# The second batch's mask converted on GpSimd, Wo loaded later and split in chunks, and the first maxima row sent by itself

## The edit

The second batch's mask is converted by GpSimd instead of VectorE: two tiles ahead of its adds in slot 3 of group 2, two at the start of group 3, all ahead of its other work there; the maxima of that batch's first group wait tile by tile. Wo and bo are loaded once the first maxima's rows have landed, ahead of the second batch's x. ScalarE copies wo_hi in four chunks, one after each exponential of slot 2 of group 0, and GpSimd makes wo_lo in four chunks at the start of group 1. The row top_hi is sent as soon as ScalarE has made it, without waiting for top_lo. In slots with an "m" item ScalarE fills the score bank for head 2 (seed) after top_hi instead of ahead of it.

```diff
@@ -73,6 +73,7 @@
...
 MAX_BANKS = 3
+CONVERTED_FIRST = (0, 1)
...
@@ -95,7 +96,8 @@
-WEIGHTS_HI = {"q": 2, "k": 4, "v": 5, "o": 6}
+WEIGHTS_HI = {"q": 2, "k": 4, "v": 5}
+OUTPUT_WEIGHTS_AT, OUTPUT_WEIGHTS_LO_AT = (0, 0, 2), (0, 1)
 CONVERT_AT = 6
...
@@ -425,11 +427,18 @@
...
-                sp.wait_ge(split_ready, count)
-                for r, src in enumerate((top_hi, top_lo)):
+                for r, (src, ready) in enumerate(((top_hi, hi_ready), (top_lo, split_ready))):
+                    sp.wait_ge(ready, count)
                     row = 3 * DH + r
...
+            def load_output_weights():
+                sp.wait_ge(mask_ready, T)
+                sp.dma_start(staged("o"), Wo.rearrange("(c p) n -> p c n", p=P)).then_inc(w_in["o"], DMA)
+                sp.dma_start(bo_all[:, :], bass.AP(tensor=bo.tensor, offset=bo.offset,
+                                                   ap=[[0, P], [1, D]])).then_inc(bo_in, DMA)
...
@@ -445,12 +454,6 @@
...
                     stack(group, count, (parts, attn_hi)[group], first=(group == 0))
-                    if group == 0:
-                        sp.wait_ge(mask_ready, T)
-                        sp.dma_start(staged("o"), Wo.rearrange("(c p) n -> p c n", p=P)).then_inc(w_in["o"], DMA)
-            sp.dma_start(bo_all[:, :], bass.AP(tensor=bo.tensor, offset=bo.offset,
-                                               ap=[[0, P], [1, D]])).then_inc(bo_in, DMA)
...
@@ -472,6 +475,8 @@
...
                                 sp.wait_ge(mask_ready, b * T + T)
+                            if first:
+                                load_output_weights()
                             load_rows(b + 1)
...
@@ -528,6 +533,15 @@
...
+            def convert_mask(b, tiles):
+                pool.wait_ge(adj_in, b * (T * DMA) + T * DMA)
+                pool.wait_ge(max_done, b * (G * MAXIMA))
+                wait(pool, work_full, work_before(b - 1))
+                for t in tiles:
+                    pool.tensor_scalar(mask_q[:, t, :], adj_sb(b)[:, t, :], 0, MASKED, ALU.is_equal,
+                                       ALU.mult).then_inc(mask_ready, 1)
...
@@ -573,15 +587,25 @@
...
             pool.wait_ge(stack_ones, STACK_SLOTS - 1)
-            for name in "vo":
-                weights_lo(name)
+            weights_lo("v")
             pool.wait_ge(w_split["v"], 1)
+            def output_weights_lo(c):
+                pool.wait_ge(w_hi_done, WEIGHTS_HI["v"] + c + 1)
+                pool.tensor_tensor(w_lo["o"][:, c, :], staged("o")[:, c, :], w_hi["o"][:, c, :],
+                                   ALU.subtract).then_inc(w_split["o"], 1)
...
                     u = b * G + g
+                    if g == 3 and not last:
+                        convert_mask(b + 1, range(len(CONVERTED_FIRST), T))
+                    if (b, g) == OUTPUT_WEIGHTS_LO_AT:
+                        for c in range(C):
+                            output_weights_lo(c)
                     if g == 3:
...
@@ -589,6 +613,8 @@
...
                     for s in range(1, 4):
+                        if (g, s) == (2, 3) and not last:
+                            convert_mask(b + 1, CONVERTED_FIRST)
                         if not (last and g == 3):
...
@@ -645,7 +671,7 @@
...
-            weights_at = {2: "q", 4: "k", 6: "v", 16: "o"}
+            weights_at = {2: "q", 4: "k", 6: "v"}
             seen = {}
...
@@ -660,8 +686,8 @@
...
-                    act.wait_ge(split_ready, splits_before(0))
-                    for r, src in enumerate((top_hi, top_lo)):
+                    for r, (src, ready) in enumerate(((top_hi, hi_ready), (top_lo, split_ready))):
+                        act.wait_ge(ready, splits_before(0))
                         row = 3 * DH + r
...
@@ -682,10 +708,13 @@
...
+            def seed(b, g, s, j):
...
                         act.wait_ge(mask_k_ready, b * T + (s + 1))
-                    act.wait_ge(exp_done, u * SCORES + (s * HG + j + 1))
+                    act.wait_ge(exp_done, (b * G + g) * SCORES + (s * HG + j + 1))
                     act.copy(score_bank[j % 2][:, :], mask_k[:, s, :]).then_inc(score_seeded, 1)
...
@@ -728,6 +757,9 @@
...
                                 exponential(b, g, s, what)
+                                light = what == 0 and any(it[1] == "m" for it in items)
+                                if not light:
+                                    seed(b, g, s, what)
                                 if (b, g, s, what) == (B - 1, G - 1) + LAST_HI:
...
@@ -738,8 +770,13 @@
...
                                     first_reciprocal(u - 1)
+                                if (b, g, s) == OUTPUT_WEIGHTS_AT:
+                                    act.wait_ge(w_in["o"], DMA)
+                                    act.copy(w_hi["o"][:, what, :], staged("o")[:, what, :]).then_inc(w_hi_done, 1)
                             if step == "hi":
                                 item(b, g, s, *what)
+                                if what[1] == "m":
+                                    seed(b, g, s, 0)
                         if s == 0 and g != 2 and not (first and g < 2):
...
@@ -786,18 +823,17 @@
...
-            def convert_mask(b):
-                dve.wait_ge(adj_in, b * (T * DMA) + T * DMA)
-                wait(dve, max_done, b * (G * MAXIMA))
-                wait(dve, work_full, 0 if b == 0 else work_before(b - 1))
+            def convert_mask():
+                dve.wait_ge(adj_in, T * DMA)
                 for t in range(T):
-                    dve.tensor_scalar(mask_q[:, t, :], adj_sb(b)[:, t, :], 0, MASKED, ALU.is_equal,
+                    dve.tensor_scalar(mask_q[:, t, :], adj_sb(0)[:, t, :], 0, MASKED, ALU.is_equal,
                                       ALU.mult).then_inc(mask_ready, 1)
...
-                if n == 0:
+                if u == G and n % HG == 0:
+                    dve.wait_ge(mask_ready, T + n // HG + 1)
+                elif n == 0:
                     dve.wait_ge(mask_ready, batch_next * T + T)
...
@@ -896,7 +932,7 @@
...
                 if n == CONVERT_AT:
-                    convert_mask(0)
+                    convert_mask()
                 products = list(PROLOGUE_MAXIMA.get(n, ()))
...
@@ -929,8 +965,6 @@
...
                         layernorm_var(b + 1)
-                    if (g, s) == (2, 3):
-                        convert_mask(b + 1)
...
@@ -1148,7 +1182,7 @@
...
                 if kind == "o":
-                    pe.wait_ge(w_split["o"], 1)
+                    pe.wait_ge(w_split["o"], C)
                     pe.wait_ge(attn_ready, b * G)
...
```

## What the kernel has to compute

```python
h = jnp.maximum(_layernorm(x, axis=-1), 0.0)
q = heads(h @ Wq + bq)
k = heads(h @ Wk + bk)
v = heads(h @ Wv + bv)
scores = jnp.einsum('bhqd,bhkd->bhqk', q, k) * scale        # scale = 32 ** -0.5
scores = jnp.where(adj[:, None] == 0, -jnp.inf, scores)
attn = jax.nn.softmax(scores, axis=-1)
out = jnp.einsum('bhqk,bhkd->bhqd', attn, v)                 # then heads merged
return x + out @ Wo + bo
```

## Where the time went without the edit

| | |
|---|---|
| time, median of 3 runs | 260.98 us (260.68 to 261.6) |
| profiled execution, its own time | 262.22 us |
| its span, slowest core (core 5) | 260.4 us |
| spans of the 8 cores | 252.9 to 260.4 us |
| mean granted TensorE clock by core | 0.98 to 1.00 |
| busy on core 5: PE / DVE / ACT / POOL | 92% / 65% / 57% / 53% |
| chain that ended last: PE / SyncE queue / ACT / DMA / DVE | 47% / 12% / 11% / 9% / 9% |

### Profiler output for the unedited kernel

One profiled execution on the slowest core, in us unless ns is written; L12 is line 12 of the kernel. 1 busy time (PEld: TensorE's weight loads), 2 busy tenths in 40 slices (PEclk: granted clock), 3 DMA queues, 4 the chain that ended last, 5 costly groups with the idle time before them and its releaser, 6 DMA issues.

```text
span 260.4 us, 3920 instructions; the slowest of 8 cores (252.9 to 260.4 us)
## 1 busy us (share of the span) xinstructions
PE 238.8 (92%) x1227; PEld 144.0 (55%) x1227; DVE 168.0 (65%) x381; ACT 149.1 (57%) x262; POOL 138.6 (53%) x110
## 2 busy tenths in 40 slices
PE   7789996889899989988999999999987999898995
PEld 7678774564356535634556556665634465522563
DVE  2785980367678936779874076807788577677444
ACT  1555026365467646846886778476945475774630
POOL 4347300636944990599276807682698166962100
PEclk9999999599999999999999999999999999997999
DMA  7995898502700465054008200559246101110004
GB/s 153 295 317 155 173 210 192 166 0 65 179 4 0 108 145 158 0 137 110 1 0 193 55 0 0 130 120 240 81 107 142 40 0 43 43 40 0 0 3 161
DMA packets 15132, 25.82 MB, mean 99 GB/s; under 512 B 2428, under 2 KB 2696, under 8 KB 15112
## 3 DMA queue, kind: packets, MB, share of 16 engines
q1 hardware_dynamic: 15024, 25.55, 38.7%
q10 hardware_dynamic: 88, 0.02, 0.0%
HBM read 10.75 MB, written 2.10 MB: 49 GB/s over the span
## 4 chain that ended last, share of the span: by engine, by line
PE 47%; SPq 12%; ACT 11%; DMA 9%; DVE 9%; issue 8%; POOL 2%; ACTq 0%; DVEq 0%; POOLq 0%
PE work L989 14%; SPq L422 9%; PE value L1097 7%; PE score L1072 6%; PE max L1041 6%; DMA prob_sum<-in_L_gnn_Wv_dram 5%; DMA stacks<-top_lo 4%; ACT probs L683 4%; PE score L1071 4%; DVE max L805 3%; PE work L1106 2%; POOL wv_lo L559 2%; PE max L1091 2%; DVE work L837 2%; ACT recip L699 1%
## 5 line engine op out<-in xcount | busy, mean ns | idle before, releaser
L805 DVE CUSTOM_DVE_ANT_0 max<-max,mask_q 128x512 f32<-128x512 f32 x128 | 86.8, 709 | 43.9 <-PE max L1041 43.3
L683 ACT ACTIVATE probs<-score 128x512 f32<-128x512 f32 x123 | 70.4, 597 | 52.0 <-PE score L1072 48.2
L552 POOL TENSOR_TENSOR prob_sum<-prob_sum,probs 128x512 f32<-128x512 f32 x49 | 63.6, 1327 | 9.9 <-ACT probs L683 9.6
L1072 PE MATMUL score<-stacks 98*128 98x512 f32 x123 | 62.3, 523 | 0.6 <-DVE score L870 0.5
L1041 PE MATMUL max<-stacks 96*128 96x512 f32 x128 | 52.9, 427 | 4.5 <-DMA stacks<-attn_hi 2.7
L545 POOL TENSOR_TENSOR prob_sum<-probs 128x512 f32<-128x512 f32 x28 | 35.8, 1299 | 38.2 <-ACT recip L639 27.5
L1041 PEld LDWEIGHTS max<-stacks 96*128 96x128 f32 x128 | 24.5, 193 | 24.3 <-DVE top L805 9.4
L1097 PE MATMUL value<-probs,v_sb 128*32 128x512 f32 x256 | 34.9, 618 | 0.0
L1071 PE MATMUL score<-mask_k,identb 128*128 128x512 bf16 x74 | 29.2, 395 | 4.8 <-DMA stacks<-top_lo 2.9
L1072 PEld LDWEIGHTS score<-stacks 98*128 98x128 f32 x123 | 24.4, 198 | 6.5 <-DVE score L870 2.9
L689 ACT CAST score<-mask_k 128x512 f32<-128x512 bf16 x40 | 23.7, 591 | 1.9
(11 more groups left out here) (147 smaller groups left out, 372.0 us busy)
## 6 DMA issues: line engine op xcount, KB each, us to landing
stacks<-parts SPq DMA_DIRECT2D x84, 128.0 KB, 2.3
x_sb<-in_x_dram SPq DMA_DIRECT2D x12, 256.0 KB, 4.7
stacks<-attn_hi SPq DMA_DIRECT2D x12, 128.0 KB, 7.3
probs<-in_L_gnn_Wq_dram SPq DMA_DIRECT2D x2, 512.0 KB, 8.0
probs<-in_L_gnn_Wk_dram SPq DMA_DIRECT2D x2, 512.0 KB, 10.4
res<-in_adj_dram SPq DMA_DIRECT2D x4, 256.0 KB, 10.9
prob_sum<-in_L_gnn_Wv_dram SPq DMA_DIRECT2D x1, 1024.0 KB, 13.6
res<-in_L_gnn_Wo_dram SPq DMA_DIRECT2D x1, 1024.0 KB, 11.6
```

The source lines that it names most:

```text
L552: pool.tensor_tensor(prob_sum[:, j, :], prob_sum[:, j, :], probs[:, s % 2, j, :], ALU.add).then_inc(add_done, 1)
L683: act.activation(probs[:, s % 2, j, :], score_bank_of(u, s, j)[:, :], ACT.Exp, scale=SCALE).then_inc(exp_done, 1)
L805: dve.tensor_tensor_reduce(scores[:, :], scores[:, :], mask_q[:, t, :], 1.0, NEG_MAX, ALU.add, ALU.max, top[:, j * T + t:j * T + t + 1]).t ...
L1072: pe.matmul(to[:, :], k_stack[0:3 * DH + 2, slot, j, s * P:(s + 1) * P], q_stack[0:3 * DH + 2, slot, j, :], start=False, stop=True, skip_g ...
```

## Timing with the edit

Slower: a run takes 1.2% more time than it did.

The changed kernel takes 264.3 us (median of 4 runs, 263.43 to 264.69) against 261.03 us for the kernel before beside it. The ratio is 1.0119, 95% interval 1.0088 to 1.015: slower by 1.2%, 3.3 us. All eight cores now end late (259.2 to 262.3 us; before, 252.9 to 260.4 us).

A forecast was written before the change was run, and what follows sets the result against it. TensorE was taken as the bound, losing time to stops and low clock. Core 5 was to gain about 6.2 less 1, or 5 us, core 4 2 less 1, or 1 us; the slowest lands between: 257.5 us, range 254.5 to 260.8.

The forecast's parts named there:

- What bounds the kernel: Whole kernel: TensorE bounds it, 92% busy; what counts is where it stands still or runs at the low clock.
- Wo's load behind the first maxima's rows frees the start of group 0: Start of group 0: top_lo lands 3.4 us sooner on core 5, 1.5 on core 4; core 5's clock gives about 2.5.
- The chunks of Wo in groups 0 and 1 cost nothing: Groups 0 and 1: 1.90 us of ScalarE and 4.52 us of GpSimd work move into slots with room.
- The early high row gains little where a stack is sent: High row's earlier leave: some 0.3 us at group 0's start, little in groups where SyncE issues a stack for 7.60 us.
- Taking the conversion off VectorE gains under 0.5 us: From 117.28 us on: the mask takes 5.63 us off VectorE, but TensorE hardly waited for it; under 0.5 us gained.
- GpSimd's conversions cost 1 us: Ahead of the scaling at 122.59 us: four tiles at 0.7 to 1.5 us make it 0 to 3 us late; 1 us lost.
- A new low-clock spell: Group 3: tile well over 1.5 us, ScalarE stalls 4 us, low clock follows, 263 us; chance of slower 0.13.

## Afterwards

### Why the prediction was wrong

The forecast was 257.5 us (range 254.5 to 260.8), faster; the kernel takes 264.3 us against 261.03 us, slower by 1.2%.

**What bounds the kernel: right.** TensorE sets the time, and what counted was where it waits and where its clock is low. It is busy for 239 us on the slowest core in both kernels; the time went into waits and low clock.

**Wo's load behind the first maxima's rows frees the start of group 0: right.** Before, the low row of the maxima of group 0 landed after 5.46 us on the slowest core and TensorE then ran 5.95 us at a clock of 0.51. In the changed kernel that row lands after 1.80 to 1.85 us on every core, the forecast having been 1.8 to 2.3 us, the clock there is 1.00, and the first refinement of a reciprocal on VectorE (newton, once a group, the same point of the program in every kernel) comes 2.6 us earlier on the mean of the cores (79.2 against 81.8 us). With this part of the change alone the kernel took 0.9829 (0.9787 to 0.987) of the time before. The sizes by core did not come out: I had 6.2 us of gain for core 5 and 2 us for core 4, and in the two profiled executions the same point came 4.3 and 4.6 us earlier on them, and 2.1 us later on core 7. Core 4 had a spell of 3.4 us at the low clock at 69 us, in group 1, which the sum did not have; such spells differ from execution to execution.

**The chunks of Wo in groups 0 and 1 cost nothing: right.** The stretch from the first to the second refinement is 25.54 us before, 25.43 us after, within the spread of the cores (25.1 to 25.9 us).

**The early high row gains little where a stack is sent: right, but the groups without one were left out of the sum.** With Wo's late load alone and with the early row and the later seed besides, the stretches from the second to the fourth refinement differ by 0.01 us at most on the mean of the cores. In the second batch the one from the sixth to the seventh has no stack to send, and with the early row and the later seed together it went from 25.59 to 24.53 us, 1.1 us less on every core.

**Taking the conversion off VectorE gains under 0.5 us: right, as far as the runs show.** The stretch from the second to the third refinement holds the conversions. With VectorE's 5.63 us in it, it takes 24.39 us before and 24.41 us with the mask put back in the changed kernel. With the conversion on GpSimd and two of the four tiles behind the scaling it takes 24.98 us. The move won nothing there in either order; what VectorE's relief is worth by itself no run separates.

**GpSimd's conversions cost 1 us: the step that failed. They cost 6.1 us, 4.7 us by the wait and 1.4 us by the low clock behind it.** The mechanism was in the prediction: four tiles ahead of the scaling of the values, which has 2.9 us before ScalarE reads it. The size of the term was wrong. I gave a tile 0.7 to 1.5 us, for which no row of the kernel before shows this operation on GpSimd, and counted a loss near the low end of what followed. A tile takes 1.92 us, two pairs 3.94 and 3.92 us, 7.86 us in all; less 2.9 us of slack that is a wait of 4.96 us, and the trace has 4.99 us (4.82 to 5.04 us on the eight cores). Even my own upper price, 6 us for four tiles, gave 3 us of lateness, and I took a third of it, though ScalarE keeps its order: exponentials and seeds stand behind that wait, and TensorE needs them. The Trainium skill, GPSIMD Engine Reference, section 4.1 (Engine selection), sends elementwise work to VectorE and calls one-input operations on GpSimd roughly line-rate; here the first half holds, and for this int32 to bf16 conversion the measured 1.92 us a tile, against 0.41 us on VectorE in the prologue and 1.50 us on VectorE beside a busy GpSimd, decides against the second.

**A new low-clock spell: named as the way to the other side, given too small a chance.** The prediction's way to the other side was a tile well over 1.5 us, a stall of ScalarE of 4 us and a new spell at the low clock, for 263 us, with a chance of 0.13 for a slower kernel. All three came: 1.92 us, 4.99 us, and a spell of 6.8 us on seven cores and 3.4 us on the eighth. It began 0.6 to 2.3 us after the end of a wait of TensorE of about 2 us; a second one of 1.4 us lies beside its start.

**The main cause of the measured outcome** is the place of GpSimd's four conversions in its queue, ahead of the scaling that ScalarE waits for. It makes the stretch from the second to the third refinement 4.7 us longer (24.39 to 29.08 us on the mean of the cores), and the low clock that follows makes the next one 1.4 us longer (28.02 to 29.43 us): 6.1 us, against 2.6 us gained up to the first refinement. The stretches behind make up another 0.4 us of gain (1.1 us less from the sixth to the seventh refinement, 0.5 and 0.2 us more in those around it), and the mean span of the cores grew by 3.1 us. That the time of the slowest core grew by nearly the same, 3.3 us, is in part luck: the first refinement scatters by an execution, and over four kernels with the late load and two without it the gain there is 1.7 us on the mean. Three runs show the cause. With the conversion alone moved to GpSimd the kernel was 2.5% slower than before (1.0165 to 1.0333). With it put back on VectorE the rest of the change was 1.0% faster (0.9809 to 0.9983). With it left on GpSimd but tiles 2 and 3 moved behind the scaling, the wait fell from 4.99 to 0.91 us, the low clock there was gone on all cores, and the kernel was 1.3% faster (0.9835 to 0.9908).

### To carry to other kernels

Before work moves to an engine with idle time, find the first result of that engine that another one waits for in order, and set its slack (here 2.9 us) against the whole price of what is put ahead of it (7.86 us); GpSimd's busy share of 53% says nothing of it. Where the price is not in the trace, take an upper bound, and carry a wait on through the engines that keep their order. If there is room only behind that result, put the work there: the same four tiles cost 6 us with all of them ahead of it and 0.6 us with two of them behind it. With VectorE doing the conversion that stretch was the shortest measured (24.39 to 24.41 us), so here nothing was to be won by the move.

### What the runs showed of the hardware

- GpSimd takes 1.92 us for a 128x512 tile from int32 to bf16 with two operations (equal to 0, times a constant), more than its 1.3 us for a sum of two 128x512 float32 tiles, though it reads one input. VectorE takes 0.41 us for it in the prologue.
- The same VectorE instruction takes 1.32 to 1.50 us (median 1.50) in group 2, where GpSimd is busy all through it, in the kernel before and in the two others with VectorE's conversion. In the prologue it takes 0.41 us where no GpSimd instruction runs as it starts. Where one does, it takes longer: on six cores of the kernel before the first tile overlaps GpSimd's instruction for 0.37 to 0.52 us and takes 0.66 to 0.80 us. In these six, and in all 96 tiles that VectorE converts in group 2 of the three kernels, VectorE's instruction ends 0.28 to 0.29 us after one of GpSimd's has ended. The Trainium skill, GPSIMD Engine Reference, section 2 (Architecture), says that GpSimd's SBUF port is shared with VectorE; the traces agree as far as VectorE's end follows GpSimd's, but no run took GpSimd's work away in group 2, so that the port is the cause is argued and not shown.
- A wait of some 2 us in TensorE that ended at 129 to 132 us, with one of 1.4 us soon after, came with a spell of 6.8 us at the 1.2 GHz level on seven cores and 3.4 us on the eighth. With waits of 0.64 us at most there, in four other kernels, no core had one. Its cost, by the times from one group's refinement to the next, was only 1.4 us on the mean.

The conversions on core 5. First two lines, kernel before: VectorE in the prologue (4 tiles, read from res) and in group 2 (duration in ns min/median/max, first and last start in us). Next two, same kernel: the prologue's timeline, where the first tile (0.76 us) meets a GpSimd instruction. Last line: GpSimd in the changed kernel.

```profile
L795 DVE TENSOR_SCALAR mask_q<-res x4: 408/413/764, 21.1 to 22.5; 128x512 bf16<-128x512 int32 x4
L795 DVE TENSOR_SCALAR mask_q<-x_sb x4: 1366/1498/1502, 117.3 to 121.4; 128x512 bf16<-128x512 int32 x4
...
19.82 1.81 POOL L574 MEMSET stacks<- 32x2048 f32 x1
21.14 1.76 DVE L795 TENSOR_SCALAR mask_q<-res 128x512 bf16<-128x512 int32 x4
...
L542 POOL TENSOR_SCALAR mask_q<-x_sb x4: 1920/1921/1937, 113.3 to 123.6; 128x512 bf16<-128x512 int32 x4
```
